# Order of rotary products, projections and transposes in the preparation of a rotary attention

**Trace summary.** One profiled execution on the slowest core, in us unless ns is written; L12 is line 12 of the kernel. 1 busy time (PEld: TensorE's weight loads), 2 busy tenths in 40 slices (PEclk: granted clock), 3 DMA queues, 4 the chain that ended last, 5 costly groups with the idle time before them and its releaser, 6 DMA issues.

```text
span 2139.6 us, 32662 instructions
## 1 busy us (share of the span) xinstructions
PE 1751.2 (82%) x12810; PEld 739.9 (35%) x12810; DVE 1310.7 (61%) x2352; ACT 1372.6 (64%) x1842; POOL 33.7 (2%) x82
## 2 busy tenths in 40 slices
PE   5867588888888785694696769999999999997388
PEld 4546311111111264563464522222222222222356
DVE  5585700000000274576897888999898999982687
ACT  1113599999999842313474717777777777776266
POOL 2000000000000000010000000000000000000000
PEclk9979899999999987796798979999999999999589
DMA  1000000000000000001000000000000000000100
GB/s 52 1 15 0 0 1 1 1 1 1 1 1 1 1 5 1 1 2 40 1 0 6 2 0 1 1 1 1 1 1 1 1 1 1 1 1 7 33 1 20
DMA packets 10525, 11.11 MB, mean 5 GB/s; under 512 B 1984, under 2 KB 8480, under 8 KB 10400
## 3 DMA queue, kind: packets, MB, share of 16 engines
q1 hardware_dynamic: 10400, 9.36, 1.5%
HBM read 8.25 MB, written 1.05 MB: 4 GB/s over the span
## 4 chain that ended last, share of the span: by engine, by line
PE 52%; ACT 19%; DVE 17%; issue 11%; DMA 0%; DVEq 0%; ACTq 0%; SPq 0%
ACT BIG L1259 14%; PE banks L1116 12%; PE banks L1138 11%; PE banks L1126 6%; PE banks L1012 3%; PE banks L996 2%; DVE W4K L2056 2%; DVE BIG L1848 2%; PE banks L656 2%; PE banks L846 2%; ACT probs L1375 1%; PE banks L607 1%; PE banks L931 1%; PE banks L935 1%; PE banks L821 1%
## 5 line engine op out<-in xcount | busy, mean ns | idle before, releaser
L1375 ACT ACTIVATE probs<-banks 128x512 f32<-128x512 f32 x1024 | 529.5, 604 | 185.2 <-PE banks L1116 183.8
L2034 DVE TENSOR_REDUCE W4K<-banks 128x2 f32<-128x1024 f32 x472 | 556.2, 1220 | 64.6 <-PE banks L1126 64.6
L1259 ACT ACTIVATE BIG<-banks 128x1536 f32<-128x1536 f32 x342 | 459.4, 1592 | 2.6 <-PE banks L684 2.5
L1116 PE MATMUL banks<-BIG 128*128 128x512 f16 x1024 | 308.7, 385 | 3.6 <-DVE W4K L2056 2.5
L696 PE MATMUL banks<-BIG 128*32 128x512 f32 x2048 | 275.8, 611 | 6.0 <-DVE W4K L1689 5.6
L1138 PE MATMUL banks<-probs,W4K 128*32 128x512 f32 x2048 | 273.0, 605 | 0.8 <-ACT probs L1375 0.6
L684 PE MATMUL banks<-BIG 32*128 32x512 f16 x1024 | 134.3, 387 | 61.8 <-ACT BIG L1259 61.6
L1116 PEld LDWEIGHTS banks<-BIG 128*128 128x128 f16 x1024 | 81.4, 97 | 289.3 <-ACT probs L1375 249.6
L1689 DVE COPY W4K<-banks 128x512 f32<-128x512 f32 x16 | 11.1, 691 | 268.0 <-PE banks L696 268.0
L1126 PE MATMUL banks<-BIG 64*128 64x512 f16 x944 | 146.8, 385 | 0.6
L1328 ACT ACTIVATE W4K<-banks 128x1024 f32<-128x1024 f32 x64 | 65.4, 1021 | 100.2 <-PE banks L996 93.3
(11 more groups left out here) (338 smaller groups left out, 1979.4 us busy)
## 6 DMA issues: line engine op xcount, KB each, us to landing
BIG<-in_m_w SPq DMA_DIRECT2D x2, 1024.0 KB, 5.5
BIG<-W4K SPq DMA_DIRECT2D x64, 1.0 KB
out<-X SPq DMA_DIRECT2D x1, 1024.0 KB, 5.1
a_proj<-in_a_proj SPq DMA_DIRECT2D x16, 1.0 KB
BIG<-in_f_B SPq DMA_DIRECT2D x1, 256.0 KB, 2.8
BIG<-in_f_A SPq DMA_DIRECT2D x1, 256.0 KB, 3.0
a_proj<-in_r_wr SPq DMA_DIRECT2D x1, 256.0 KB, 2.8
W4K<-in_r_br SPq DMA_DIRECT2D x1, 256.0 KB, 3.0
```

What stands on the lines that cost most here:

```text
L1116: pe.matmul(ps[score_bank(m)], RK[:, head, kt * P:(kt + 1) * P], RQ[:, head, i % NC * CT:(i % NC + 1) * CT], start=True, stop=True).then_i ...
L1259: act.activation(cprobs[:, m % CRING:m % CRING + w, :], banks[:, m % (2 * CW):m % (2 * CW) + w, :], ACT.Exp, scale=1.0 / (S_COS * S_COS * ...
L1375: act.activation(probs[:, kt % 2, j, :], ps[score_bank(m)], ACT.Exp, scale=1.0 / (S_ROT * S_ROT * (DH + RD) ** 0.5)).then_inc(rexp_done, 1)
L2034: dve.tensor_reduce(mxp[:, b % 2, col0:col0 + TPC * NC + 1:TPC * NC], banks[:, bank:bank + 2, :], AX, ALU.max).then_inc(ring_taken, 1)
```

**Starting point.**

| | us |
|---|---|
| median of 3 runs | 2142.67 |
| lowest, highest | 2141.48, 2142.83 |
| the profiled execution's own time | 2141.66 |
| its span in the trace | 2139.6 |
| TensorE busy | 1751.2 (82%) |
| ScalarE busy | 1372.6 (64%) |
| VectorE busy | 1310.7 (61%) |

**Reference program.**

```python
q = (x @ Wq + bq).reshape(B, S, H, Dh)      # S = 2048, H = 16, Dh = 8
k = (x @ Wk + bk).reshape(B, S, H, Dh)
v = (x @ Wv + bv).reshape(B, S, H, Dh)
r = (x @ Wr + br).reshape(B, S, H, Dr)      # Dr = 32
q = jnp.concatenate([q, r], axis=-1)
k = jnp.concatenate([k, r], axis=-1)
scores = jnp.einsum('bqhd,bkhd->bhqk', q * scale, k)
attn = jax.nn.softmax(scores, axis=-1)
out = jnp.einsum('bhqk,bkhd->bqhd', attn, v).reshape(B, S, H * Dh)
return out @ Wo + bo
```

**Patch.** On TensorE `rot_qkv` is cut into three parts of four matmuls, issued behind the third group of transposes of the tiles 0, 1 and 2 of the chunk before; the next but one chunk's input transposes stand there in tile 3. The rotary product of the tile two ahead stands behind the second group of each tile. VectorE normalizes chunk 1 directly after chunk 0, later chunks one chunk earlier than before, and takes the next chunk's projections behind its stack of tile 3 instead of ahead of it. ScalarE copies the transposed inputs at the matching places.

```diff
-            def rot_qkv(c):
-                transposed(6, c)
-                if c > 0:
-                    pe.wait_ge(v_ready, 2 * NC + c)
-                for t in range(TPC):
-                    for j in range(3):
-                        mm = pe.matmul(ps[2 + j][:, t * P:(t + 1) * P], rot_xnT[c % 2][:, t * P:(t + 1) * P],
-                                       r_wqkv[:, j * D:(j + 1) * D], start=True, stop=True)
-                mm.then_inc(qkv_psum, 1)
+            def rot_qkv(c, third):
+                if c == NC:
+                    return
+                if third == 0:
+                    transposed(6, c)
+                    if c > 0:
+                        pe.wait_ge(v_ready, 2 * NC + c)
+                for n in range(TPC * third, TPC * third + TPC):
+                    t, j = divmod(n, 3)
+                    mm = pe.matmul(ps[2 + j][:, t * P:(t + 1) * P], rot_xnT[c % 2][:, t * P:(t + 1) * P],
+                                   r_wqkv[:, j * D:(j + 1) * D], start=True, stop=True)
+                if third == 2:
+                    mm.then_inc(qkv_psum, 1)
...
                     mm.then_inc(rT_psum, 1)
+                    if v == 1 and c * TPC + t + 2 < NT:
+                        rotary((c * TPC + t + 2) // TPC, (t + 2) % TPC)
+                    if v == 2:
+                        if t < TPC - 1:
+                            rot_qkv(c + 1, t)
+                        elif c + 2 < NC:
+                            front(6, c + 2)
 
             front(6, 0)
-            rot_qkv(0)
+            for third in range(3):
+                rot_qkv(0, third)
             rotary(0, 0)
+            rotary(0, 1)
+            front(6, 1)
             for c in range(NC):
-                more = c + 1 < NC
-                rotary(c, 1)
-                rot_transposes(c, 0)
-                if more:
-                    front(6, c + 1)
-                rotary(c, 2)
-                rot_transposes(c, 1)
-                if more:
-                    rot_qkv(c + 1)
-                rotary(c, 3)
-                rot_transposes(c, 2)
-                if more:
-                    rotary(c + 1, 0)
-                rot_transposes(c, 3)
+                for t in range(TPC):
+                    rot_transposes(c, t)
...
+                    if t == TPC - 1 and v == 2 and c + 2 < NC:
+                        rot_front(c + 2)
 
             rot_front(0)
+            rot_front(1)
             for c in range(NC):
-                rot_copies(c, 0)
-                if c + 1 < NC:
-                    rot_front(c + 1)
-                for t in range(1, TPC):
+                for t in range(TPC):
                     rot_copies(c, t)
...
             front(6, 0)
+            front(6, 1)
             rot_take(0)
             for c in range(NC):
-                more = c + 1 < NC
-                rot_stack(c, 0)
-                if more:
-                    front(6, c + 1)
-                rot_stack(c, 1)
-                rot_stack(c, 2)
-                if more:
+                for t in range(TPC - 1):
+                    rot_stack(c, t)
+                if c + 2 < NC:
+                    front(6, c + 2)
+                rot_stack(c, TPC - 1)
+                if c + 1 < NC:
                     rot_take(c + 1)
-                rot_stack(c, 3)
```

**Forecast.** VectorE was taken to bound the stage: 5.8 + 2.0 + 1.1 = 8.9 us off its path, less 1 us for a near tie and 1.5 us for the slow first tile, about 6.5 us net; 2136.0 us expected, range 2132.8 to 2140.0.

**Outcome.** About level: a run takes 0.28% less time than it did.

The changed kernel took 2136.2 us in the median of 8 runs (2131.83 to 2138.24), the kernel before 2142.25 us in 8 runs beside it: a ratio of 0.9972, with a 95% interval of 0.9963 to 0.9982, or 6.05 us less. The profiled execution took 2137.43 us, its span is 2135.3 us.

The account below looks back on a forecast made before the run.

Parts of the forecast that it names:

- The bound: Stage the change touches, about 95 us: VectorE is the limit, busy 17.54 of 20.00 us in its undisturbed middle.
- The two waits that go: VectorE's waits for TensorE: 5.8 us at the head take for projections and 2.0 us for the rotary product should go.
- The normalization moved into the first wait: VectorE at the stage's start: chunk 1's normalization, 1.11 us, moves into the 6.5 us wait for the first projections.
- What comes back: Losses set against the gain: 1 us for VectorE against TensorE and ScalarE, 1.5 us for the slow-clock first tile.
- The first tile, at the low clock: First tile at 1.2 GHz: inserted products cost nearly double, the third stack waits for its transposes; 1.5 us more.
- A near tie between VectorE and the pair of TensorE and ScalarE: Gaps in ScalarE's copies make a tile about 4.7 us, 18.8 us a chunk against VectorE's 19.3; 1 us taken.
- The other side: The forecast's strongest way to a slower kernel, ending near 2145 us; chance of slower 0.04.
- The rival: Inserted products fully between ScalarE's copies: 5.8 us a tile, 23 us a chunk against about 21.4; slower, chance 0.04.

**Why the prediction was right.**

The measured time was 2136.2 us, 0.28% below before, where 2136.0 was forecast. (The forecast's own terms, 8.9 us less 2.5 us, make 6.4 us and 2136.3 us; it wrote about 6.5 us and 2136.0.) The main cause is that VectorE, which bounds the preparation stage, waits far less for products that stood late in TensorE's order: behind the first projections it waited 5.8 us for projections and 2.0 us for a rotary product, and in the changed kernel 2.7 us in all. The stage shrank from 97.3 to 89.9 us. Of these 7.35 us, 5.1 are the waits and about 1.0 is a normalization that left VectorE's path. Of the rest, 0.7 us lie behind VectorE's last stack, where TensorE's granted clock was 0.77 from 1230 to 1235 us in the profile before and 1.00 from 1225 to 1235 us in the one after; the prediction had no term for that, and one profile of each does not show that the change is its cause.

**The bound.** VectorE was taken as the limit, busy 17.54 of 20.00 us in the middle of the stage. It holds: afterwards it was busy 19.55 of 20.00 us there, and from take to take a chunk needs 19.3 us (1170.30 to 1189.55 us), the figure in the sum.

**The two waits that go, 5.8 and 2.0 us.** They went, but not as two separate terms, as the sum has them. With the take alone moved behind the stack of tile 3 the kernel slowed to 2146.41 us against 2142.03, since that stack then waited 2.5 to 2.9 us in three chunks for a rotary product behind the projections. With the rotary product alone moved two tiles ahead it took 2141.11 us, no difference shown: the takes waited 8.3 us in place of 5.8. With both together it took 2133.93 us, and VectorE did not wait at all behind the first projections. The two are one gain: TensorE runs its matmuls in program order, so while one product still stands late, the wait that is taken away at the other turns up at it. The Trainium skill ("TensorE: Matmul & The Clock Gate", section "Architectural detail: the array is 16× 32×32, not 1× 128×128") says that TensorE's queue can pull weight loads ahead of matmuls in flight; the trace agrees (in the changed kernel a weight load for the next transposes starts at 1163.78 us inside a rotary product that runs from 1163.30 to 1164.38 us), and in the rows of this stage that did not free the waiting product.

**The normalization moved into the first wait, 1.1 us.** It ran inside it: the wait for the first projections shrank from 6.5 to 4.1 us. It helped little in the end. The kernel with the take and the rotary product moved, which leaves the normalization in its old place, has a stage of 88.3 us and no wait at the third stack. The changed kernel with the projections left whole, which moves the normalization, has 88.0 us; there VectorE reaches the third stack sooner and waits 0.9 us for transposes and products that TensorE runs at a granted clock of 0.50.

**What comes back, 2.5 us.** The total came close, 2.7 us in the profiled run and 2.6 us in a second one, but that is in part luck, since its two terms erred in opposite directions. The first tile, at the low clock, was put at 1.5 us and cost 0.7; the clock rose while that tile ran, so that its rotary product took 1.67 us and its third of the projections already the 1.11 us of the full clock. A near tie between VectorE and the pair of TensorE and ScalarE was put at 1 us; 2.0 us came, all of them in the third chunk, behind a slice with a granted clock of 0.69. Of these, 1.45 us are waits for a stack buffer, that is for the transposes of the tile two before, in whose midst a third of the projections now took 1.77 us in place of 1.11; the other 0.55 us is the take's wait for the last third. The pair was less close than forecast, 4.49 us a tile in place of 4.7, that is 18.0 us a chunk against VectorE's 19.3; what was close was the last third, which ended 0.7 us ahead of the take at the full clock and just as the take was due in the chunk behind the slow first tile. The Trainium skill ("TensorE: Matmul & The Clock Gate", section "What's actually happening") has the clock at 1.2 GHz by default and at 2.4 once TensorE is busy; the trace agrees as far as it goes: it shows both levels, and TensorE had stood idle 2.46 us for a stack at 1195.73 us, whereupon its next rotary product took 1.70 us in place of 1.08.

**The part of the change that the prediction credited wrongly.** It said that the projections are early because they are complete within tile 2's transposes, with a whole stack of about 4 us between tile 2 and the take. The third inside tile 2's transposes ended 0.7 us ahead of the take at best, and held it up by 0.55 us in the third chunk, since TensorE runs these transposes while VectorE already writes the next stack. Left whole behind tile 1, the projections ended 2.0 us ahead of the first take that follows them and 1.0 us ahead in the chunk with a dip of the clock, the kernel took 2130.54 us, and its interval lies below the changed kernel's. The dip, of the same size in the same slice, cost VectorE nothing. Issuing the thirds behind a tile's transposes, not between them, closed ScalarE's gaps (4.04 us a tile) and still took 2135.47 us, with 0.85 and 1.42 us of waits at two takes. So the thirds gave back part of the gain by finishing late, in whichever place. How much is only partly located: the stages differ by 1.9 us, the medians of the two kernels by 5.3 to 5.7 us. The start of the stage, ahead of which the instructions are the same, lies 3.15 us apart in two profiles of the changed kernel itself, so one profile of each cannot place the rest; that stays open.

**The other side.** The rival, inserted products that stand fully between ScalarE's copies at 5.8 us a tile, did not come: 4.49 us. (Its own figures, 1.6 us more in each of three chunks, make about 2147.5 us, where it named 2145.)

**What to carry to other kernels.**

When an in-order engine feeds another, add up what each product has in hand (end of the product to the start of its use) before and after a reordering; a wait taken away at one product can turn up, larger, at the one queued behind it, so test the moves together as well as alone. Prefer to finish the next stage's product early and whole over spreading it in pieces whose last one ends just in time: with the projections whole, 1.0 us was left in hand behind a dip of the clock, and in pieces, with 0.7 us in hand at the full clock, a dip of the same size cost 2.0 us.

**What was not expected of the hardware.**

In a stage that VectorE bounds, TensorE's clock can fall in the middle of steady work: a wait of 2.46 us for one stack was followed by a 5 us slice at a granted 0.69. TensorE's timeline in the changed kernel shows it, and, in the last line, a wait of 2.22 us that was followed by the full clock (granted 1.00 from 1215 to 1220 us):

```profile
1195.73 1.07 PE L1055 MATMUL banks<-ident,probs 128*128 128x128 f16 x16 [2.46 <-DVE probs L1998]
1196.63 1.70 PE L1033 MATMUL banks<-a_proj,xnT 128*128 128x512 f32 x2
1198.13 1.06 PE L1055 MATMUL banks<-ident,probs 128*128 128x128 f16 x8
1198.98 1.77 PE L1044 MATMUL banks<-a_wqkv,W4K 128*128 128x128 f32 x8
...
1215.97 1.07 PE L1055 MATMUL banks<-ident,probs 128*128 128x128 f16 x16 [2.22 <-DVE probs L1998]
```

At the full clock the rotary products took 1.08 us and a third of the projections 1.11 us. In the profiles of the changed kernel a dip came in the third chunk both times; the second profile shows another in the fourth (0.75 from 1215 to 1220 us), behind a wait of 2.21 us, which cost VectorE nothing. The kernel with the take and the rotary product moved, and nothing else, shows 1.00 in every slice from 1160 to 1225 us. TensorE's idle time ahead of the first transposes of the second to fourth chunk was 1.35 us in the kernel before and 1.00 to 1.40 us in that one, and the clock did not fall there; in the changed kernel it was 1.79 to 2.47 us, and the clock fell behind three of six. So the change may itself bring the dips about, by letting TensorE run out of work for longer; this was not tested, and with waits as long followed by either level, the traces do not show what decides.

Behind the first score matmul the two profiles of the changed kernel ran 1.2 us longer than the profile of before (1002.7 and 1002.6 against 1001.5 us). The other profiles of this case run from 1000.8 to 1003.3 us there with the same instructions, so the difference lies within their spread; what makes the spread was not tried and stays open.
